# Moving taps of the first turn's depthwise convolution from GpSimd to VectorE, in a window-attention and MLP kernel

### Which function is being tuned?

```python
for i in range(NH):                                  # 4 heads
    if i > 0:
        feat = feat + chunks[i]
    qkv = _conv1x1(feat, Wqkv[i], bqkv[i])
    q, k, v = jnp.split(qkv, [KEY_DIM, 2 * KEY_DIM], axis=1)
    q = conv_general_dilated(q, Wdw[i], (1, 1), [(2, 2), (2, 2)], feature_group_count=KEY_DIM) + bdw[i]   # 5x5, 25 taps
    attn = jnp.einsum('bcn,bcm->bnm', q, k) * SCALE + bias[i]
    attn = jax.nn.softmax(attn, axis=-1)
    feat = jnp.einsum('bdm,bnm->bdn', v, attn).reshape(Bw, D, H, W)
    feats.append(feat)
...
src2 = _conv1x1(jax.nn.relu(concatenate(feats)), Wproj, bproj)
x = _layernorm_cf(src + src2, norm1_w, norm1_b)
h = _conv1x1(jax.nn.gelu(_conv1x1(x, Wfc1, bfc1)), Wfc2, bfc2)
return _layernorm_cf(x + h, norm2_w, norm2_b)
```

### What was edited?

In turn 0 alone VectorE has 18 taps instead of 15 and GpSimd 2 of its own instead of 5; ScalarE keeps its 5 products, which GpSimd adds. All other turns keep 15 and 5. The counts that the semaphore waits need become methods of `Turn`. In `q_split` of turn 0 the negation of the bias table moves from between the joins to behind the split. Each turn of the first three heads has its own semaphore for its stored relus instead of one of two; ahead of the first projection load SyncE waits for the turns of the first group only, and after the store of the first window of the last head is issued.

```diff
-DVE_TAPS, POOL_TAPS = 15, 5
-TAPS_BY = {-1: 7, 0: 11, 1: DVE_TAPS}
 ACT_TAPS_AT = (-2, -1, -1, 0, 1)
+ACT_TAPS = len(ACT_TAPS_AT)
+TAPS_BY = {-1: 9, 0: 14, 1: 18}, {-1: 7, 0: 11, 1: 15}
+POOL_TAPS = 2, 5
...
+        self.taps_by, self.pool_taps = TAPS_BY[t > 0], POOL_TAPS[t > 0]
+        self.dve_taps = max(self.taps_by.values())
...
-        s_rf = [sem(f"relu_stored{b}") for b in range(2)]
+        s_rf = [sem(f"relu_stored{t}") for t in range(TURNS - GROUPS)]
...
                 if t.t == TURNS - 1:
 
-                    for n in range(2):
-                        await_(s_rf[n], 32 * ((TURNS - GROUPS + 1 - n) // 2))
                     store_last(0)
+                    for i in range(HEADS - 1):
+                        await_(s_rf[GROUPS * i], 32)
                     await_(s_rl[0], 32)
                     load_proj(0)
...
-            for p in range(NPAIRS):
-                await_(s_rl[p], 32)
+            for stored in (*s_rf, *s_rl):
+                await_(stored, 32)
...
             def q_split(t):
 
-                done = t.t * CONV_STEPS + DVE_TAPS
+                done, rest = t.conv0() + t.dve_taps, conv[(t.dve_taps - 1) % 2][:, :]
                 dve.wait_ge(v_conv, done)
-                dve.tensor_tensor(q_total, q_total, conv[0][:, :], ALU.add).then_inc(v_conv, 1)
-                if t.t == 0:
-                    nb = nbias[:, :, :, :].rearrange("p a b c -> p (a b c)")
-                    dve.wait_ge(s_tab, 48)
-                    dve.tensor_scalar(nb, nb, -1.0, None, ALU.mult).then_inc(s_setv, 1)
+                dve.tensor_tensor(q_total, q_total, rest, ALU.add).then_inc(v_conv, 1)
                 dve.wait_ge(v_conv, done + 1)
-                dve.wait_ge(g_conv, (t.t + 1) * POOL_STEPS)
+                dve.wait_ge(g_conv, t.pool_end())
                 dve.tensor_tensor(q_total, q_total, conv_pool[:, :], ALU.add).then_inc(v_conv, 1)
...
                 dve.tensor_tensor(q_lo[:, :], q_total, q_hi[:, :].bitcast(F32), ALU.subtract).then_inc(v_qs, 1)
+                if t.t == 0:
+                    nb = nbias[:, :, :, :].rearrange("p a b c -> p (a b c)")
+                    dve.wait_ge(s_tab, 48)
+                    dve.tensor_scalar(nb, nb, -1.0, None, ALU.mult).then_inc(s_setv, 1)
```

More of the change, by code:

```diff
@@ L123, in __init__, with added_by, conv0, pool0 @@
         self.last = self.head == HEADS - 1
+        self.taps_by, self.pool_taps = TAPS_BY[t > 0], POOL_TAPS[t > 0]
+        self.dve_taps = max(self.taps_by.values())
+        assert self.dve_taps + self.pool_taps + ACT_TAPS == TAPS
+        self.conv_steps = self.dve_taps + 2
+        self.pool_order = [("own", 0), ("own", 1)]
+        for n in range(max(self.pool_taps - 2, ACT_TAPS)):
+            self.pool_order += [("act", n)] if n < ACT_TAPS else []
+            self.pool_order += [("own", n + 2)] if n + 2 < self.pool_taps else []
+    def added_by(self, kind, n):
+        before = self.pool_order[:self.pool_order.index((kind, n)) + 1]
+        return sum(2 if k == "own" and m else 1 for k, m in before)
+    def conv0(self):
+        return sum(t.conv_steps for t in ALL_TURNS[:self.t])
+    def pool0(self):
+        return sum(t.added_by(*t.pool_order[-1]) for t in ALL_TURNS[:self.t])
+    def pool_end(self):
+        return self.pool0() + self.added_by(*self.pool_order[-1])
 ALL_TURNS = [Turn(t) for t in range(TURNS)]
-def added_by(kind, n):
-    before = POOL_ORDER[:POOL_ORDER.index((kind, n)) + 1]
-    return sum(1 if k == "act" or m == 0 else 2 for k, m in before)
 def front_of(step):
@@ L411, in store_relu @@
                     sp.dma_start(relu_d[GROUP * t.g:GROUP * (t.g + 1), 64 * (i % 2):64 * (i % 2) + 64, i // 2, h, :]
-                                 .rearrange("p d n -> d p n"), relu[t.t % 2][64 * h:64 * h + 64, :, :]).then_inc(s_rf[t.t % 2], 16)
+                                 .rearrange("p d n -> d p n"), relu[t.t % 2][64 * h:64 * h + 64, :, :]).then_inc(s_rf[t.t], 16)
             def block_k(t):
@@ L731, in copy_q @@
                 if t.t >= 1:
-                    act.wait_ge(g_conv, t.t * POOL_STEPS)
+                    act.wait_ge(g_conv, t.pool0())
                 act.activation(qpad[:, 2:2 + WR, 2:2 + WR], src, ACT.Identity, bias=col("bq", t.head)).then_inc(a_q, 1)
@@ L741, in tap_product @@
                 if n < 2 and t.t > 0:
-                    act.wait_ge(g_conv, t.t * POOL_STEPS)
+                    act.wait_ge(g_conv, t.pool0())
                 if n >= 2:
-                    act.wait_ge(g_conv, t.t * POOL_STEPS + added_by("act", n - 2))
+                    act.wait_ge(g_conv, t.pool0() + t.added_by("act", n - 2))
                 act.wait_ge(a_q, t.t + 1)
-                k = DVE_TAPS + POOL_TAPS + n
+                k = TAPS - ACT_TAPS + n
                 act.activation(win(tap_act[n % 2][:, :]), tap_of(k), ACT.Copy, scale=col("dw", t.head * TAPS + k)).then_inc(a_tap, 1)
@@ L796, in relu_pair @@
                 elif p == 0 and t.t > 1:
-                    act.wait_ge(s_rf[t.t % 2], t.t // 2 * 32)
+                    act.wait_ge(s_rf[t.t - 2], 32)
                 if pair == 0:
@@ L887, in conv_taps @@
                     if k >= 2:
-                        dve.wait_ge(v_conv, t.t * CONV_STEPS + k - 1)
+                        dve.wait_ge(v_conv, t.conv0() + k - 1)
                     out, w = conv[k % 2][:, :], col("dw", t.head * TAPS + k)
@@ L894, in conv_taps @@
                     else:
-                        to = q_total if k == DVE_TAPS - 2 else out
+                        to = q_total if k == t.dve_taps - 2 else out
                         ins = dve.scalar_tensor_tensor(win(to), tap_in_psum(k), w, win(out), ALU.mult, ALU.add)
@@ L900, in q_split @@
             def q_split(t):
-                done = t.t * CONV_STEPS + DVE_TAPS
+                done, rest = t.conv0() + t.dve_taps, conv[(t.dve_taps - 1) % 2][:, :]
                 dve.wait_ge(v_conv, done)
-                dve.tensor_tensor(q_total, q_total, conv[0][:, :], ALU.add).then_inc(v_conv, 1)
-                if t.t == 0:
-                    nb = nbias[:, :, :, :].rearrange("p a b c -> p (a b c)")
-                    dve.wait_ge(s_tab, 48)
-                    dve.tensor_scalar(nb, nb, -1.0, None, ALU.mult).then_inc(s_setv, 1)
+                dve.tensor_tensor(q_total, q_total, rest, ALU.add).then_inc(v_conv, 1)
                 dve.wait_ge(v_conv, done + 1)
-                dve.wait_ge(g_conv, (t.t + 1) * POOL_STEPS)
+                dve.wait_ge(g_conv, t.pool_end())
                 dve.tensor_tensor(q_total, q_total, conv_pool[:, :], ALU.add).then_inc(v_conv, 1)
-                dve.wait_ge(v_conv, done + 2)
+                dve.wait_ge(v_conv, t.conv0() + t.conv_steps)
                 if t.t >= 1:
@@ L1063, in _ @@
                     scale_attended((s - TURN_LAG) // 2)
-                if t and k in TAPS_BY:
-                    conv_taps(t, TAPS_BY.get(k - 1, 0), TAPS_BY[k])
+                if t and k in t.taps_by:
+                    conv_taps(t, t.taps_by.get(k - 1, 0), t.taps_by[k])
                 b, p = pair_of(s)
@@ L1107, in conv_taps @@
             def conv_taps(t):
-                done = t.t * POOL_STEPS
+                done = t.pool0()
                 pool.wait_ge(a_q, t.t + 1)
@@ L1113, in conv_taps @@
                 else:
-                    pool.wait_ge(v_conv, t.t * CONV_STEPS)
-                for kind, n in POOL_ORDER:
+                    pool.wait_ge(v_conv, t.conv0())
+                for kind, n in t.pool_order:
                     if kind == "own":
-                        k = DVE_TAPS + n
+                        k = t.dve_taps + n
                         out, w = tap if n else conv_pool, col("dw", t.head * TAPS + k)
@@ L1121, in conv_taps @@
                         if n:
-                            pool.wait_ge(g_conv, done + added_by("own", n) - 1)
+                            pool.wait_ge(g_conv, done + t.added_by("own", n) - 1)
                             pool.tensor_tensor(conv_pool[:, :], conv_pool[:, :], tap[:, :], ALU.add).then_inc(g_conv, 1)
@@ L1125, in conv_taps @@
                         pool.wait_ge(a_tap, t.t * ACT_TAPS + n + 1)
-                        pool.wait_ge(g_conv, done + added_by("act", n) - 1)
+                        pool.wait_ge(g_conv, done + t.added_by("act", n) - 1)
                         pool.tensor_tensor(conv_pool[:, :], conv_pool[:, :], tap_act[n % 2][:, :], ALU.add).then_inc(g_conv, 1)
```

### What does the profiler show before the change?

How to read it: one execution, slowest core, us unless ns; L and a number is a source line. 1 busy time by engine, 2 the same in 40 slices (tenths; PEclk the granted TensorE clock), 3 DMA queues, 4 the chain that set the end, 5 groups by cost and what they waited for, 6 DMA issues and landing times.

```text
span 532.6 us, 8971 instructions; the slowest of 8 cores (527.2 to 532.6 us)
## 1 busy us (share of the span) xinstructions
PE 480.3 (90%) x2868; PEld 417.0 (78%) x2868; DVE 321.7 (60%) x862; ACT 298.8 (56%) x625; POOL 294.6 (55%) x366
## 2 busy tenths in 40 slices
PE   4488888888889879999999999999999999999981
PEld 2377777777778779998888888888888888888981
DVE  8579999999999583274345536444743464252443
ACT  4368988889989574543544354435434443544530
POOL 6978888887555213544465354536453644454541
PEclk9679999999999898999999999999999999999995
DMA  8542455554323323011002100110210020001010
GB/s 213 130 126 68 116 127 123 125 124 108 80 62 91 90 65 86 1 39 41 0 2 69 40 0 28 51 40 1 44 36 22 2 61 1 0 1 39 2 40 22
DMA packets 33675, 30.84 MB, mean 58 GB/s; under 512 B 5499, under 2 KB 27899, under 8 KB 33629
## 3 DMA queue, kind: packets, MB, share of 16 engines
q1 hardware_dynamic: 33629, 30.27, 22.6%
HBM read 16.15 MB, written 6.89 MB: 43 GB/s over the span
## 4 chain that ended last, share of the span: by engine, by line
PE 70%; DVE 17%; issue 3%; DMA 3%; POOL 3%; ACT 3%; SPq 1%; DVEq 0%; POOLq 0%; ACTq 0%
PE bank L662 26%; PE bank L675 26%; DVE conv L897 5%; DVE nscore L939 4%; PE bank L613 3%; PE bank L582 3%; PE bank L514 3%; PE bank L639 2%; PE bank L552 2%; ACT prob L779 2%; PE bank L565 1%; PE bank L642 1%; DMA relu_d<-relu 1%; DVE room L924 1%; DVE attended L953 1%
## 5 line engine op out<-in xcount | busy, mean ns | idle before, releaser
L1175 POOL TENSOR_TENSOR room<-x_in,h_hi 128x504 fp32r<-128x504 f32 (+2 forms) x112 | 140.2, 1251 | 158.0 <-ACT x_in L825 81.0
L822 ACT ACTIVATE h_hi<-bank,vecs 128x504 fp32r<-128x504 f32 (+2 forms) x112 | 72.1, 643 | 172.9 <-PE bank L662 172.9
L675 PE MATMUL bank<-h_hi,w2h 128*128 128x504 f32 (+2 forms) x224 | 82.9, 370 | 0.1
L675 PE MATMUL bank<-room,w2h 128*128 128x504 f32 (+2 forms) x224 | 82.9, 370 | 0.0
L675 PE MATMUL bank<-h_hi,w2l 128*128 128x504 f32 (+2 forms) x224 | 82.8, 370 | 0.0
L825 ACT ACTIVATE x_in<-bank,vecs 128x504 f32<-128x504 f32 (+2 forms) x112 | 71.2, 636 | 0.0
L582 PE MATMUL bank<-vt,probt 98*98 98x98 f32 x576 | 63.3, 254 | 0.0
L779 ACT ACTIVATE prob<-nscore,nmax 98x196 f32<-98x196 f32 x144 | 57.9, 452 | 4.9 <-DVE nmax L939 3.9
L662 PE MATMUL bank<-room,w1h 128*128 128x504 f32 x192 | 59.9, 393 | 0.0
L582 PEld LDWEIGHTS bank<-vt,probt 98*98 98x98 f32 x576 | 57.3, 171 | 0.0
L552 PE MATMUL bank<-room 128*98 128x392 f32 x72 | 31.6, 438 | 25.4 <-DVE nmax L939 20.7
(11 more groups left out here) (122 smaller groups left out, 908.0 us busy)
## 6 DMA issues: line engine op xcount, KB each, us to landing
x_in<-in_xa SPq DMA_DIRECT2D x12, 294.0 KB, 5.0
room<-room SPq DMA_DIRECT2D x24, 147.0 KB, 2.5
room<-room SPq DMA_DIRECT2D x36, 98.0 KB, 2.0
relu_d<-relu SPq DMA_DIRECT2D x18, 147.0 KB, 3.8
proj_in<-relu_d SPq DMA_DIRECT2D x9, 168.0 KB, 2.9
y<-in_xr SPq DMA_DIRECT2D x9, 168.0 KB, 3.2
out<-r SPq DMA_DIRECT2D x9, 168.0 KB, 2.3
y<-in_xr SPq DMA_DIRECT2D x6, 196.0 KB, 3.0
```

Of the source, the lines that this page charges most:

```text
L675: mm = pe.matmul(acc[c][:, 0:T], w[:, f, c * P:(c + 1) * P], x[:, (p * FB + f) % HRING, 0:T], start=f == 0 and n == 0, stop=f == FB - 1 an ...
L822: act.activation(h_hi[:, b % HRING, 0:T], hid[f % 2][:, 0:T], ACT.Gelu, bias=col("b1", f)).then_inc(a_g, 1)
L1175: pool.tensor_tensor(h_lo[:, b % HRING, 0:T], h_f[b % 3][:, 0:T], h_hi[:, b % HRING, 0:T].bitcast(F32), ALU.subtract).then_inc(g_hl, 1)
```

### What were the times without the change?

| what | before |
|---|---|
| median of 3 runs | 533.58 us (533.15 to 534.84) |
| the profiled execution | 534.43 us, its span 532.6 us |
| spans of the 8 cores | 527.2 to 532.6 us |
| TensorE busy | 480.3 us (90%) |
| VectorE busy | 321.7 us (60%) |
| ScalarE busy | 298.8 us (56%) |
| GpSimd busy | 294.6 us (55%) |
| chain that ended last, by engine | PE 70%, DVE 17%, issue 3%, DMA 3%, POOL 3%, ACT 3% |
| granted TensorE clock, 22 to 35 us | 0.63 |
| granted TensorE clock, 49 to 160 us | 1.00 |
| granted TensorE clock, 250 to 400 us | 1.00 |

### What happened to the run time?

Change in run time: -0.37%.

The changed kernel takes 531.67 us (median; 529.36 to 536.02) against 533.75 us in the runs beside it. The ratio is 0.9963 with a 95% interval of 0.9950 to 0.9977: 2.0 us saved, between 1.2 and 2.7 us. The profiled execution has a span of 530.0 us on its slowest core, against 532.6 us; over the eight cores the mean span of that one execution is 526.4 us, against 529.6 us. Executions in which the cores of one die ran at a lower clock, at 547 us and more, are left out of all ratios and means.

The account below looks back on a forecast made before the run. The first scores were taken to wait for GpSimd's half of the first turn's convolution, any shift reaching the end nearly whole. Sum: 533.6 - 2.65 (add) + 0.2 (stacking of k) - 0.3 (semaphores) = 530.9 us, range 529.5 to 532.8 us.

Parts of the forecast that it names:

- the start: First turn's convolution: GpSimd's sum added 2.65 us sooner, of which the later stacking of k may take back 0.2 us.
- the semaphores: Store of the last head's first window, ahead of the first projection: can go some 0.4 us sooner, counted as 0.3 us.
- What bounds the start: First turn's split of q waits for GpSimd's last add at 17.66 us, though VectorE's half is together by 14.01 us.
- GpSimd's end: GpSimd's convolution chain in the first turn: three taps fewer, 3.3 us less, ending near 14.3 us or sooner.
- VectorE's join: VectorE's half of the first turn's convolution: three taps more, 1.03 us, moving its join from 13.65 to 14.7 us.
- The add: VectorE adding GpSimd's sum in the first turn: near 15.1 instead of 17.75 us, 2.65 us saved.
- The stacking of k: DMA issued just ahead of q's stacking: moves 1 us later and may take back 0.2 us.
- The negation itself: Behind the first split, about 1.2 us: ends before the scores have landed, delays only the next turn's first taps.
- A shift at the start reaches the end nearly whole: Attention runs turn by turn at almost constant pace with all else queued behind, so the first scores' shift carries through.
- The way to a slower time: Longer low clock around first scores, then one per cent lower in last stage: 1.5 and 3.3 us lost, 535.7 us; slower 0.04.

### Why was the prediction right, and where its terms were off?

The prediction was 530.9 us, in a range of 529.5 to 532.8 us, faster; measured are 531.67 us. It counted 2.75 us saved, 2.45 us from the start and 0.3 us from the semaphores. The start gave 2.0 us, the semaphores nothing that can be measured.

**What bounds the start: right, and the main cause.** The prediction said that the split of the first turn's q waits for GpSimd's part of the convolution while VectorE's own part is long ready, and that three taps moved, with the negation out of the way, let the first scores start earlier. Behind each core's first tap (median of eight cores) GpSimd's sum is added at 7.25 instead of 10.14 us, and the first scores start at 11.81 instead of 14.41 us. With taps and negation changed and the semaphores as before, they start at 11.82 us and the kernel takes 0.9959 of the time before (0.9940 to 0.9978), the same as the whole change's 0.9963 (0.9950 to 0.9977). That earlier start, 2.6 us, is the cause of the 2.0 us measured.

**The parts of it.** GpSimd's end was put near 14.3 us or sooner; it was 13.55 us. VectorE's join was put at 14.7 us by adding three taps of 0.34 us; it was 14.53 us, and in the median of the cores it moved by 0.80 instead of 1.03 us. The add was to move 2.65 us and moved 2.89 us in the median. The stacking of k, which SyncE issues ahead of q's, was to take back 0.2 us and took 0.3 us. The negation itself was put at about 1.2 us behind the split; on core 5 it took 1.35 us there, beside GpSimd's splitting of weights, and held up the next turn's first tap by 0.7 us, which still came earlier than before, as forecast. Each half alone gives less: with the taps alone the first scores move by 2.04 us, since the negation then stands in VectorE's way; with the negation alone by 0.75 us, as one GpSimd product falls from 1.25 to 0.52 us. Together these would be 2.79 us; with both changed it is 2.60 us.

**A shift at the start reaches the end nearly whole: right, with some loss for an earlier start.** With 12 taps on VectorE and 8 on GpSimd the first scores started 3.55 us later, the kernel took 4.5 us more (3.0 to 6.0), and the mean span of the cores grew by 3.6 us. With the whole change the first scores started 2.6 us earlier and the time fell by 2.0 us (1.2 to 2.7), the mean span by 2.1 us (1.8 to 2.4). With the taps alone it was 2.04 us at the first scores and 1.4 us (1.0 to 1.9) in the mean span. With taps and negation changed it was 2.6 us and 2.4 us (1.9 to 2.8). So of an earlier start up to some 0.5 us is lost on the way, which the prediction did not count. Which wait takes it, no run here shows. The stacking DMAs of the later turns are one candidate. The first turn's took 1.98 us, and in the chain of the slowest core of the changed kernel a later one holds up the first scores of its turn for 4.51 us, from 131.12 to 135.63 us, after which the granted clock is low for a while (us, PE busy, PEclk, DMA share, GB/s):

```profile
136.00:150.00 14.00, 13.20 (x106) 0.89 0.23 63
197.00:201.00 4.00, 3.96 (x13) 0.57 0.13 29
```

But such waits stand in both kernels: in the chains of the first 160 us, six of the eight cores of the changed kernel have at least one that takes 3 us or more, and so have five before the change.

**The step that missed: the semaphores, counted 0.3 us.** The prediction read from the slowest core that the store of the last head's first window was issued 0.5 us after its relu had ended, and took it that the store, the load and the projection would move up. Changed alone, the semaphores and SyncE's order gave 0.9997 (0.9973 to 1.0022), and 0.1 us less in the mean span, give or take 0.4 us: nothing, or too little to be seen. Two of the eight cores had that gap (0.5 us; the other six 0.1 us). On core 0, one of the six, the store followed the store before it by 4.66 us before the change and by the same 4.66 us with the semaphores alone, since the relu was the last wait. On the two, the gap closed and the load still did not move: the load of the projection's input followed that earlier store by 7.84 and 8.23 us before, and by 7.92 and 8.12 us with the semaphores alone; in the median of the eight cores it was 7.9 us in both. Core 5 of the changed kernel issued its store right behind its relu, at 167.50 us, and the load came 3.51 us later, at 171.01 us; on the slowest core before, it was 2.78 us (168.12 to 170.90 us). The load waits for that store to land; why the landing takes longer where the store is issued sooner stays open.

**The way to a slower time** was a longer stretch at half clock around the first scores, and then a lower clock in the fully busy last stage. Neither came. On average the cores had 11.9 us at half clock in their first 45 us, against 14.5 us before, and from 200 to 500 us the granted clock was 1.00 on all cores of both kernels. The 11.9 us are no gain of the change either: one execution with the semaphores alone, the same program up to there as the kernel before, had 11.9 us too. With taps and negation changed it was 14.1 us and the gain was whole. Over all executions the time at half clock, worked out from each core's mean clock and span, fell by 2.7 ± 0.9 us with the change and by 2.0 ± 1.0 us with the taps alone, and rose by 3.9 ± 1.6 us with 12 and 8 taps: about as much as the first scores moved, as TensorE is at half clock while it waits for them (0.50 from 15 to 22 us on the slowest core before). With taps and negation it fell by 4.4 ± 1.5 us. The shift of 2.6 us is more than the gain, so the clock isn't needed to explain it; that it gave a little, and a later wait took as much away, is not excluded.

### What carries over to other kernels?

When several engines share a reduction, balance it separately in the prologue: there nothing runs beside it, and the share that suits the steady state left VectorE waiting 2.6 us for GpSimd. The engine that has just been relieved makes another the last, here VectorE, so work with a later reader (the negation) belongs behind the join at the same time. Take a wait for a gain only if it is the last to end on most cores, and if what stands behind it would move too; here the gap was on two cores of eight, and closing it moved no load. And where the metric is the slowest core, compare the mean span of the cores over all executions: it scatters less than the metric, and a single profiled execution was off by 1.1 us here.

### What did the runs show of the hardware?

- A VectorE operation slowed GpSimd and was slowed by it. The negation of 98x1568 fp32 values took 0.96 to 1.95 us over all cores and kernels, 0.97 us where GpSimd was idle at its start and 1.35 us beside GpSimd's splits of weights, and a GpSimd product beside it took 1.25 instead of 0.52 us. The later of two such operations ended shortly behind the earlier one: before the change that product started 0.31 us behind the negation's start and ended 0.37 us behind its end, and with the taps alone, on core 4, the negation of 1.95 us started 0.15 us behind a GpSimd operation and ended 0.83 us behind its end. The Trainium skill, "GPSIMD Engine Reference", section "8. Key points", says that GpSimd shares its SBUF interfaces with VectorE and that VectorE instructions in a 2-port mode or with two SBUF inputs contend with it. These rows fit that statement; that the negation, which has one input, runs in a 2-port mode is read from no row here.
- Useless matmuls in TensorE's idle time ahead of the first scores made the kernel before 1.5 us faster (0.3 to 2.7), and the mean span of its cores 0.9 us shorter (0.6 to 1.2). On core 6 the granted clock from 15 to 22 us rose from 0.50 to 0.76, and from 22 to 35 us from 0.63 to 0.74.
- A stretch at half clock at the change from attention to MLP, or soon behind it, has its price. Over all eight traces, 27 cores had a granted clock of 1.00 from 1 us before their first MLP matmul to 14 us behind it, and took 331.4 to 331.8 us from that matmul to the end; 37 cores had 0.89 there and took 332.6 to 333.2 us. The step of 1.3 us is as much as half of this change's gain, and it falls on some cores of every kernel.
